# The last batch's second expert on ScalarE's queue, with three idle TensorE steps before the expert product

## The diff under test

In the last batch SyncE reads one expert number and loads the first expert's A and B. ScalarE, at the end of its order, reads the other number and loads the second expert's A and B on its own queue. On TensorE three `D` steps are put between `g` and `m` of the last batch.

```diff
-WARM, WARM_EARLY = 19, 11
+WARM, WARM_EARLY = 22, 11
...
 LAST = {
     "pe": ...
-          "tvtVQvVtvVvVySSoSnSfpgppSSSSmrreTsTTVtVtTVvtvVtvVVvVyVonDpprfpgrsDDttvmvttDvveyDoDDDfgme",
+          "tvtVQvVtvVvVySSoSnSfpgppSSSSmrreTsTTVtVtTVvtvVtvVVvVyVonDpprfpgrsDDttvmvttDvveyDoDDDfgDDDme",
     "act": ...
-           "mynrrqfvkuxxmgmxxmmyfg",
+           "mynrrqfvkuxxmgmxxmmyfgA",
...
-ONCE = {"peW": 12, "actW": 14, "dveW": 14, "dveb": 1, "spP": STREAM.count("w"), "peD": WARM}
+ONCE = {"peW": 12, "actW": 14, "actA": 1, "dveW": 14, "dveb": 1, "spP": STREAM.count("w"), "peD": WARM}
...
                 if b:
                     go.wait_ge(ffn_raw, b)
-                chosen = [eng.value_load(topi[0:1, n:n + 1], min_val=0, max_val=E - 1) for n in range(2)]
+                mine = range(2 if b < NB - 1 else 1)
+                chosen = [eng.value_load(topi[0:1, n:n + 1], min_val=0, max_val=E - 1) for n in mine]
                 for n, e in enumerate(chosen):
...
+            def last_expert(_):
+                b, n = NB - 1, 1
+                go.wait_ge(picked, b + 1)
+                go.wait_ge(ffn_raw, b)
+                e = eng.value_load(topi[0:1, n:n + 1], min_val=0, max_val=E - 1)
+                eng.dma_start(ya[:, :, n * R:(n + 1) * R],
+                              expA[bass.ds(e, 1), :, :].rearrange("o p (c r) -> (o p) c r", r=R)
+                              ).then_inc(experts_A_landed, 16)
+                eng.dma_start(yb[n * R:(n + 1) * R, :],
+                              expB[bass.ds(e, 1), :, :].rearrange("o p n -> (o p) n")).then_inc(experts_B_landed, 16)
...
-                             "g": gate_exps})
+                             "g": gate_exps, "A": last_expert})
```

## The computation

```python
def gates(cls_tok, Wr):                       # first token of each batch
    logits = cls_tok @ Wr.T                   # 8 experts
    top_vals, top_idx = top_k(logits, 2)
    return softmax(only the two chosen)       # the others are 0

gates = gates(x[:, 0, :], Wr)
mid = einsum('blh,erh->belr', x, A)           # A: 8 x 64 x 512
expert_out = einsum('belr,ehr->belh', mid, Bw)
x = x + einsum('be,belh->blh', gates, expert_out)
```

## The kernel as it stood

| what | value |
|---|---|
| median of 3 runs | 812.44 us (810.79 to 813.38) |
| the profiled execution: its own time, its span | 811.63 us, 809.5 us |
| TensorE (PE) busy | 773.8 us, 96% |
| VectorE (DVE) busy | 651.6 us, 80% |
| ScalarE (ACT) busy | 518.6 us, 64% |
| share of the chain that ended last | PE 83%, DVE 9%, ACT 4%, issue 2%, DMA 2% |

### Its profile

One profiled execution on the slowest core, in us unless ns is written; L12 is line 12 of the kernel. 1 busy time (PEld: TensorE's weight loads), 2 busy tenths in 40 slices (PEclk: granted clock), 3 DMA queues, 4 the chain that ended last, 5 costly groups with the idle time before them and its releaser, 6 DMA issues.

```text
span 809.5 us, 13654 instructions
## 1 busy us (share of the span) xinstructions
PE 773.8 (96%) x4824; PEld 625.8 (77%) x4824; DVE 651.6 (80%) x1329; ACT 518.6 (64%) x959; POOL 264.9 (33%) x182
## 2 busy tenths in 40 slices
PE   8999999999999999999999999999999999999984
PEld 7988787878878787877878787887878777777763
DVE  5567897979888897978889797988889789888562
ACT  4654947568484957669494856848496675848240
POOL 2223324342333234332434334333323424233200
PEclk9999999999999999999999999999999999999996
DMA  9896667575757666574857667475756665644011
GB/s 349 284 314 212 202 221 221 194 214 164 245 174 237 192 212 207 178 245 154 253 164 242 195 210 228 143 240 178 244 191 217 200 193 189 204 152 148 1 40 39
DMA packets 63442, 159.64 MB, mean 197 GB/s; under 512 B 22288, under 2 KB 22544, under 8 KB 63376
## 3 DMA queue, kind: packets, MB, share of 16 engines
q1 hardware_dynamic: 62944, 158.36, 61.2%
q10 hardware_dynamic: 432, 0.43, 0.2%
HBM read 154.57 MB, written 4.19 MB: 196 GB/s over the span
## 4 chain that ended last, share of the span: by engine, by line
PE 83%; DVE 9%; ACT 4%; issue 2%; DMA 2%; SPq 0%; POOL 0%; DVEq 0%
PE bank_self L308 7%; PE bank_self L310 7%; PE bank_self L309 7%; PE bank_scores L338 7%; PE bank_scores L335 7%; PE bank_scores L336 7%; PE bank_cross_out L361 7%; PE bank_cross_out L364 6%; PE bank_cross_out L362 6%; PE bank_self L301 4%; PE bank_transposed L301 4%; PE bank_scores L301 3%; PE bank_self L425 2%; PE bank_self L375 2%; PE bank_self L419 2%
## 5 line engine op out<-in xcount | busy, mean ns | idle before, releaser
L512 ACT ACTIVATE ctx_high<-ctx_raw 128x1024 fp32r<-128x1024 f32 x256 | 268.5, 1080 | 34.6 <-PE bank_scores L338 20.9
L878 POOL TENSOR_TENSOR ctx_low<-ctx_raw,ctx_high 128x1024 fp32r<-128x1024 f32 x64 | 162.9, 2546 | 315.8 <-ACT ctx_high L512 315.7
L656 DVE TENSOR_TENSOR ctx_low<-ctx_raw,ctx_high 128x1024 fp32r<-128x1024 f32 x192 | 237.3, 1246 | 14.2 <-ACT ctx_high L512 13.9
L361 PE MATMUL bank_cross_out<-ctx_high,cross_probT_high 128*128 128x512 f32 x256 | 109.3, 427 | 10.1 <-DVE cross_probT_low L704 10.0
L335 PE MATMUL bank_scores<-ctx_high,cross_qT_high 128*128 128x512 f32 x256 | 107.6, 420 | 0.0
L364 PE MATMUL bank_cross_out<-ctx_low,cross_probT_high 128*128 128x512 f32 x256 | 101.0, 395 | 0.0
L338 PE MATMUL bank_scores<-ctx_low,cross_qT_high 128*128 128x512 f32 x256 | 100.4, 392 | 0.0
L362 PE MATMUL bank_cross_out<-ctx_high,cross_probT_low 128*128 128x512 f32 x256 | 100.4, 392 | 0.0
L336 PE MATMUL bank_scores<-ctx_high,cross_qT_low 128*128 128x512 f32 x256 | 100.0, 391 | 0.0
L308 PE MATMUL bank_self<-wqkv_high,tokensT_high 128*128 128x512 f32 x192 | 76.4, 398 | 0.5 <-DVE tokensT_low L740 0.5
L594 ACT ACTIVATE self_scores<-bank_self,self_max 128x128 f32<-128x128 f32 x256 | 73.4, 422 | 2.5 <-DVE self_max L767 2.5
(11 more groups left out here) (132 smaller groups left out, 1523.1 us busy)
## 6 DMA issues: line engine op xcount, KB each, us to landing
ctx_raw<-ctxT SPq DMA_DIRECT2D x128, 512.0 KB, 3.9
ctx_raw<-ctxN SPq DMA_DIRECT2D x128, 512.0 KB, 4.4
ctx_raw<-wdT SPq DMA_DIRECT2D x12, 512.0 KB, 5.6
x_in<-x SPq DMA_DIRECT2D x16, 256.0 KB, 5.4
expert_A<-expA SPq DMA_DIRECT2D x32, 128.0 KB, 3.2
expert_B<-expB SPq DMA_DIRECT2D x32, 128.0 KB, 2.9
out<-x_normed_third SPq DMA_DIRECT2D x16, 256.0 KB, 5.2
ctx_raw<-wc SPq DMA_DIRECT2D x2, 512.0 KB, 5.8
```

Source lines behind the costliest of these rows:

```text
L361: eng.matmul(bank_o[:, :], ph, vh, start=g == 0 and tile == 0, stop=False)
L512: eng.activation(hi[:, n % SPLIT, :], raw[:, slot, :], ACT.Copy).then_inc(ctx_high, 1)
L656: eng.tensor_tensor(lo[:, n % SPLIT, :], raw[:, C_PLACE[n] % RAW, :], f32(hi[:, n % SPLIT, :]), ALU.subtract).then_inc(low_dve, 1)
L878: eng.tensor_tensor(lo[:, n % SPLIT, :], raw[:, C_PLACE[n] % RAW, :], f32(hi[:, n % SPLIT, :]), ALU.subtract).then_inc(low_pool, 1)
```

## Timing with the edit

Change in run time: -0.27%.

| what | before | changed |
|---|---|---|
| median | 811.49 us (8 runs) | 809.65 us (8 runs, 807.64 to 811.91) |
| ratio of the runs, 95% interval | | 0.9973 (0.9961 to 0.9985) |
| the profiled execution: its own time, its span | 811.63 us, 809.5 us | 811.91 us, 809.9 us |

By the ratio the kernel became faster by 0.27%, about 2 us. The profiled execution of the changed kernel is the slowest of its eight, so its span doesn't show the gain, but its tail does. The tail is counted here from the start of the last gate products on VectorE to the start of its last addition, which is stored and ends the kernel. It was 11.17 us before (795.15 to 806.32) and is 9.60 us after (797.13 to 806.73): 1.57 us shorter.

The account below looks back on a forecast made before the run. One chain was taken to set the end in the last 14 us, with TensorE waiting for the second expert. Savings of 0.9 + 0.95 + 1.04 = 2.9 us gave a forecast of 809.5 us, range 808.2 to 812.6 us.

Parts of the forecast that it names:

- the most likely case: Whole kernel: faster by over 0.3%, chance 0.53, against 0.41 within 0.3% and 0.06 slower.
- the wait for the second expert's load and the two products at half clock: Last 14 us: TensorE waits for the second expert's load, landing 2.79 us after issue, then two products of 2.09 us each.
- The load issued 1.3 us sooner on ScalarE's queue: Last batch: second load issued near 797.5 instead of 798.80, landing after 2.79 us near 800.3 instead of 801.59.
- the loads of B stay off the chain: Last batch: the products of expert B are loaded earlier too and stay off the chain.
- the burst of 24 idle transposes: TensorE's last wait: issued at 796.2, clock just fallen, ends near 800.7 and releases the first product 0.9 us earlier than 801.63.
- The first product at 1.14 us: First expert product after the last wait: at 2.4 GHz it takes 1.14 us, 0.95 us less.
- The second product halved: Second expert product at the end: halved, about 1.04 us less.
- The strongest way to a slower kernel: Kernel end: clock stays down, 24 transposes take 5.56 us, end at 801.8, products stay slow, 812.6 us; slower overall: 0.06.

## Review

### Why the prediction held, and where three of its steps did not

The forecast was 809.5 us in a range of 808.2 to 812.6, the most likely case being faster by over 0.3%; the kernel took 809.65 us, with a ratio to the kernel before of 0.9973 (0.9961 to 0.9985). The gain was put at 2.9 us and came out at about 2 (1.84 by the medians, 2.2 by the ratio); 0.27% lies just inside the 0.3% that was named as the bound. That the time itself came out within 0.15 us is luck: the forecast started from 812.44 us, the median of three runs, which eight runs put at 811.49, and this error of 0.95 us made up for the gain that was put too high.

The main cause of the gain: in the last batch one chain sets the end, and the change shortened two of its links. ScalarE's queue issues the second expert's load of A sooner, which brings A in 0.66 us earlier in the profiled execution; the idle steps keep TensorE at 2.4 GHz, so that the first expert product takes 1.17 us in place of 2.09. Together that is 1.58 us, and the tail between the last gate products and the last addition went from 11.17 to 9.60 us, 1.57 less. (Of the 0.66 us, 0.09 are the gate product ahead of the load, 0.37 us in place of 0.46. It ran as fast with the queue and no idle steps, so this part comes from where the clock fell in the trace of the kernel before and not from the idle steps.) The two parts are separate: with the load on ScalarE's queue and no idle steps the ratio was 0.9985 (0.9972 to 0.9998) and both products stayed at 2.09 us; with the idle steps and both experts loaded by SyncE it was 0.9985 (0.9975 to 0.9996) and A landed no earlier. Their sum, 0.30%, is what both do together, within the intervals. Each part by itself lies only just clear of no change.

Point by point:

- That the wait for the second expert's load and the two products at half clock set the end: right; they are still the largest links of the chain.
- The load issued 1.3 us sooner on ScalarE's queue and landing after the same 2.79 us: the first half held roughly (1.15 us sooner; ScalarE's read of the expert number took 0.48 us against 0.28 on SyncE), the second did not in this trace, where it landed after 3.28 us. In the six traces of these kernels the last-issued A took 2.73 to 3.28 us. With B held back until A had landed it took 2.73 us, with B not held but without the idle steps 2.81, with the idle steps on SyncE's queue alone 2.97, so what stretches it is open. The Trainium skill, page "DMA: Bandwidth & Descriptors", section "Queues, rings and completion order", says that the SyncE and ScalarE queues run on the same 16 DMA engines, which take turns between them. The changed kernel's trace agrees in that both queues moved packets in the same 3.58 us up to the landing (600 and 560 packets); no run shows the turns. What the second queue gained differs by trace. It let the second load be issued 0.30 us after the first in place of 0.80. In the changed kernel that was lost again: from the first A issue to the landing of both it took 3.59 us on one queue (798.00 to 801.59) and 3.58 us on two (799.33 to 802.91), so there the gain is the expert number that SyncE no longer reads first. With the queue and no idle steps it took 3.12 us (797.85 to 800.97), so there the earlier issue counted as well.
- That the loads of B stay off the chain: right, but by little. The later of them was issued at 800.39 and took 3.8 us, so it landed near 804.2, with the second product starting at 804.62.
- That the burst of 24 idle transposes begins just after the clock has fallen, takes 4.5 us and is what releases the first product, 0.9 us earlier: this step failed in the profiled execution. The clock was still up, the burst took 2.82 us, and TensorE then waited 2.2 us for the load, so the load set the start, 0.66 us earlier. A case much like the forecast one does occur: with the idle steps and both loads on SyncE's queue, the traced execution had the clock fall early in the burst, which took 4.49 us, 1.71 us over its full pace of 2.78 (the transposes at the start of the kernel before had been 1.7 over). Even so it ended 1.2 us ahead of the load. Where the fall lies against the tail differs from execution to execution, and the forecast took one trace's fall as fixed.
- The first product at 1.14 us, 0.95 us less: right (1.17 us, 0.92 less).
- The second product halved, 1.04 us less: this is the step of the sum that was not paid. It took 2.09 us as before, as the clock fell to 0.50 just ahead of it, after a burst, 2.2 us of waiting and a product of 1.2 us. With five idle steps, 40 transposes in 4.57 us that leave 0.4 us of waiting, both products ran at full clock in the one trace, the tail was 8.60 us, and the ratio was 0.9959 (0.9944 to 0.9975). So the missing microsecond can be had. That the three steps lost it by ending too far ahead of the load is the likely reading and is not shown: the place of the fall differs from execution to execution, and the two ratios overlap. A mean granted clock of 0.999 or 1.000, which leaves no room for a fall ahead of the second product, was measured in 2 of 8 runs with three steps and in 5 of 9 with five, too few to tell the two apart.

The strongest way to a slower kernel, a clock that stays down through the burst and beyond it, was seen in none of the four traces with idle steps.

### What to carry to other kernels

At the end of a kernel, where one chain is left, read the granted clock stretch by stretch: a wait for a transfer costs its own length and can double the matmuls behind it, here 2.09 us in place of 1.17. Idle work for TensorE in such a wait is worth trying up to the landing: five steps, ending 0.4 us ahead of the load, kept the clock for both products, where three, ending 2.2 us ahead, kept it for the first. That is one trace each, and the medians don't tell the two apart. Read the clock by stretch too before the mean of a whole execution is taken as a sign of its end, since a fall elsewhere lowers it as well. A second issuing queue pays by the work that its sequencer takes over, here the read of an expert number, and its transfers are not to be counted on to land as fast as before: they took 2.73 to 3.28 us on it, 2.79 and 2.97 on SyncE's.

### What the runs showed of the hardware

- The fall of the clock is not tied to a place in the program. At the end it came during the gate product in the kernel before (rows below), early in the burst with the idle steps alone, and behind the first product in the changed kernel, though the program is the same up to the gate product in all three.

```profile
795.60:795.80 0.20, 0.06 (x1) 0.09 (x1) 0.00 (x0) 0.00 (x0) 0.00 (x0) 1.00 0.00 0
795.80:796.00 0.20, 0.20 (x2) 0.20 (x2) 0.00 (x0) 0.00 (x0) 0.00 (x0) 0.67 0.00 0
796.00:796.20 0.20, 0.19 (x1) 0.09 (x1) 0.00 (x0) 0.00 (x0) 0.00 (x0) 0.50 0.00 0
```

- Near 50 us the clock fell in four of the six traces (0.50 to 0.66 in stretches of 2 us between 48 and 54 us) and not in the other two (1.00). In the 2 us from 46 to 48 us TensorE had been busy for 0.52 to 1.47 us in the four, and for 1.11 and 2.00 us in the two, so how much it idled just before does not alone decide it.
- Reading an expert number from memory into a register took 0.28 us on SyncE and 0.48 us on ScalarE.
- The transposes at the start of the kernel vary too: the same 32 took from 5.05 to 6.53 us in the six traces.
